# The place of a pair's four bias loads in SyncE's program, before or behind the transfers of the softmax inverses

### What is the reference?

```python
sim = einsum('bhij', q, k) + bias            # bias: 16 x 512 x 512, plus a null column
sim = where(causal_mask, neg, sim)
attn = softmax(where(mask_p, sim, neg))
out = einsum('bhij,bjd->bhid', attn, v)      # then @ Wo, layernorm, * g_out
x = x + out
```

### What was edited?

The block that waits for `neg_ok` and issues the four loads stands ahead of `inverse_out` and `inverse_in` of the same step, no longer behind them. It acts in the first batch of pairs 1 to 6. Conditions, sizes and buffers are the same.

```diff
             def body(p, par, j):
                 for b in range(B):
+                    if b == 0 and p > 0 and p + 1 < PAIRS:
+
+                        sp.wait_ge(neg_ok, NU * ordinal(p - 1, B - 1) + NU)
+                        load_bias(p + 1, 1 - par)
                     one = back(p, b, 1)
                     by_dma = one and one[0] != PAIRS - 1
                     if by_dma:
                         inverse_out(*one)
                         inverse_in(*one)
-                    if b == 0 and p > 0 and p + 1 < PAIRS:
-
-                        sp.wait_ge(neg_ok, NU * ordinal(p - 1, B - 1) + NU)
-                        load_bias(p + 1, 1 - par)
```

### What does the profiler show before the change?

The page is one execution under the profiler, slowest core; times in us unless marked ns, Lnnn a source line. Parts: engine busy times, 40 slices in busy tenths (PEclk is TensorE's granted clock), DMA queues, the critical chain, the costliest instruction groups (busy, mean ns, idle before and its releaser), DMA issues.

```text
span 196.5 us, 4184 instructions
## 1 busy us (share of the span) xinstructions
PE 185.8 (95%) x1264; PEld 145.1 (74%) x1264; DVE 163.2 (83%) x489; ACT 139.4 (71%) x386; POOL 69.3 (35%) x168
## 2 busy tenths in 40 slices
PE   7999999999999999999999999989999998998980
PEld 2687789868769687786869696767769695967750
DVE  6778777788989798979779898979798797978685
ACT  2734435468989797969697797969697886978440
POOL 7360984201450353215131602342160306021243
PEclk9999999999999999999999999999999999999995
DMA  5949900000010641092037106410930371010003
GB/s 139 230 101 310 309 14 0 2 3 0 2 57 7 151 174 57 24 270 88 3 85 243 57 3 176 149 57 19 260 106 3 102 224 58 3 55 3 0 0 108
DMA packets 20244, 17.95 MB, mean 91 GB/s; under 512 B 5877, under 2 KB 16254, under 8 KB 20222
## 3 DMA queue, kind: packets, MB, share of 16 engines
q1 hardware_dynamic: 19422, 17.29, 30.2%
q10 hardware_dynamic: 800, 0.39, 0.7%
HBM read 16.93 MB, written 0.75 MB: 90 GB/s over the span
## 4 chain that ended last, share of the span: by engine, by line
PE 85%; DVE 8%; issue 3%; ACT 2%; POOL 0%; DVEq 0%
PE bank L953 66%; PE bank L1141 17%; DVE xn L894 1%; ACT hidden L607 1%; DVE neg_s L844 1%; ACT q_both L571 1%; PE bank L1077 1%; DVE stats L882 1%; PE bank L1206 0%; PE bank L973 0%; DVE q_both L779 0%; DVE xnT_lo L787 0%; DVE hidden L694 0%; POOL rstd L394 0%; ACT xnT_hi L545 0%
## 5 line engine op out<-in xcount | busy, mean ns | idle before, releaser
L607 ACT ACTIVATE hidden<-neg_s,neg_max 128x512 f32<-128x512 f32 (+3 forms) x128 | 71.0, 555 | 16.8 <-DVE neg_max L844 15.0
L844 DVE CUSTOM_DVE_ANT_0 neg_s<-bank,bias_sb,neg_null_now 128x512 f32<-128x512 f32 (+3 forms) x128 | 65.7, 546 | 14.0 <-PE bank L953 13.6
L1141 PE MATMUL bank<-ident,hidden 128*128 128x128 f32 x320 | 48.5, 275 | 0.1
L953 PE MATMUL bank<-k_hi,q_both 128*128 128x512 f32 (+3 forms) x128 | 45.0, 357 | 2.9 <-issue 1.5
L1141 PEld LDWEIGHTS bank<-ident,hidden 128*128 128x128 f32 x320 | 36.5, 141 | 2.7 <-issue 0.4
L953 PE MATMUL bank<-probsT,v_sb 128*64 128x256 f32 (+3 forms) x264 | 38.0, 431 | 0.0
L953 PE MATMUL bank<-k_lo,q_one 65*128 65x512 f32 (+3 forms) x128 | 37.6, 324 | 0.0
L953 PEld LDWEIGHTS bank<-k_hi,q_both 128*128 128x128 f32 x128 | 24.2, 189 | 12.1 <-issue 7.2
L267 ACT ACTIVATE probsT<-bank 128x512 f32<-128x512 f32 x40 | 23.6, 590 | 10.5 <-PE bank L1141 10.1
L953 PEld LDWEIGHTS bank<-probsT,v_sb 128*64 128x64 f32 x264 | 16.4, 136 | 17.2 <-issue 15.4
L269 DVE COPY probsT<-bank 128x512 f32<-128x512 f32 x40 | 27.5, 687 | 1.5 <-PE bank L1141 0.7
(11 more groups left out here) (156 smaller groups left out, 238.6 us busy)
## 6 DMA issues: line engine op xcount, KB each, us to landing
bias_sb<-fside_16xSxS_dram SPq DMA_DIRECT2D x8, 512.0 KB, 6.3
inv_wide<-inv_dram SPq DMA_DIRECT2D x28, 128.0 KB, 2.9
bias_sb<-fside_16xSxS_dram SPq DMA_DIRECT2D x8, 384.0 KB, 4.9
bias_sb<-fside_16xSxS_dram SPq DMA_DIRECT2D x8, 256.0 KB, 4.1
bias_sb<-fside_16xSxS_dram SPq DMA_DIRECT2D x8, 128.0 KB, 3.2
wq_sb<-L_cond_Wq_dram SPq DMA_DIRECT2D x1, 512.0 KB, 3.7
wo_sb<-L_cond_Wo_dram SPq DMA_DIRECT2D x1, 512.0 KB, 8.7
out_dram<-x_sb SPq DMA_DIRECT2D x3, 128.0 KB, 1.8
```

Source lines behind the costliest of these rows:

```text
L607: nc.scalar.activation(probs[:, b, h, at_t[t]:at_t[t] + w], neg_s[:, (b + i) % 2, off:off + w], ACT.Exp, bias=neg_max[:, b, h * QT + t:h * ...
L844: nc.vector.tensor_tensor_reduce(out=neg_s[:, (b + i) % 2, off:off + w], in0=S_BANK[(b + i) % 2][:, off:off + w], in1=bias_sb[:, par, h, a ...
L953: return nc.tensor.matmul(o, a, b, start=start, stop=stop, skip_group_check=loose)
L1141: last = nc.tensor.transpose(T_BANK[(b + i) % 2][:, cols(c)], probs[:, b, h, at:at + P], ident[:])
```

### How long did it take before?

| quantity | value |
|---|---|
| median of 3 runs | 197.98 us (197.89 to 198.46) |
| profiled execution: its own time, its span | 198.24 us, 196.5 us |
| TensorE (PE) busy | 185.8 us, 95% of the span |
| VectorE (DVE), ScalarE (ACT), GpSimd (POOL) busy | 83%, 71%, 35% |
| chain that ended last: PE, DVE, "issue" | 85%, 8%, 3% |
| POOL's wait for loads of `bias_sb` | 11.5 us, 6 times |
| SyncE's wait until the inverse lies in DRAM | 14.3 us, 10 times |
| a load of `inv_wide`, from issue to landing | 2.9 us (median) |
| the four bias loads, each from its issue to landing | 3.2, 4.1, 4.9, 6.3 us (medians) |

### What happened to the run time?

The edit hardly moved the run time (-0.38%).

Timed in turn with the kernel before, the changed kernel takes 196.93 us (median of 20 runs, 196.29 to 197.66), the kernel before 197.75 us (196.48 to 200.13): a ratio of 0.9962 with a 95% interval of 0.9944 to 0.9981, so 0.75 us faster, with 0.4 to 1.1 us inside the interval. The profiled execution took 197.6 us, its span is 195.9 us.

What follows compares the result with a forecast made beforehand. TensorE in the attention, busy 95% of the span, was taken to bound the kernel. Removing 1.5 us of its idle time, perhaps 0.1 to 0.2 more, with the inverse's delay costing nothing, gave 196.5 us, range 195.8 to 198.4.

Steps and rivals of the forecast that it cites:

- The path: At pair boundaries: late bias holds GpSimd 1.94 us, masking takes 1.49 us, then q_one; TensorE idles 0.43 us.
- The gain: TensorE's idle time ahead of the scores, 1.5 us in three places, goes; perhaps 0.1 to 0.2 us more elsewhere.
- The price: The inverse, leaving at 97.68 with the bias under way until about 101, loses about 1 us by sharing queues.
- which the slack takes: The inverse, alone landed near 103.1 and used at 104.53, has 1.4 us to spare for about 1 us delay.
- The way to a slower end: In-order queues delay the inverse; VectorE, TensorE lose about 1 us in each of six pairs: about 202.5 us; slower: chance 0.17.
- the rival: The way to a slower end: in-order queues, about 1 us lost in each of six pairs; slower: chance 0.17.

### Why was the prediction right, and where its sum was off?

**The main cause.** The kernel became 0.75 us faster because the four bias loads of the next pair, issued ahead of the inverse's transfers, land before GpSimd asks for them, so that GpSimd makes `q_one` (the tiles that TensorE multiplies first in a pair) in time and TensorE does not idle ahead of a pair's first scores. Before, TensorE idled there 0.43, 0.11, 0.55 and 0.52 us at four of the boundaries. That it is `q_one`, and not the order of the transfers, was shown from both sides. With only `q_one` moved ahead of the masking on GpSimd, and the loads left where they were, the kernel took 196.95 us against 197.64 (ratio 0.9967, 0.9942 to 0.9992), about as much as the change brings, and in its trace TensorE idled at no boundary; an earlier timing of the same kernel, 196.98 us against 197.42 (0.9981, 0.9952 to 1.0011), had left it open. With the change in place and an addition of 1.89 us put in front of `q_one`, TensorE idled again at six boundaries, and at the first of them, for 0.55 us, the profile names `q_one` as what it waited for; six pairs took 107.66 us, against 107.80 before and 106.61 after the change.

**The path.** The prediction read the chain late bias, GpSimd's wait of 1.94 us, masking of 1.49 us, `q_one`, TensorE, although the profile put TensorE's idle time down to nothing ("issue"). This held: GpSimd waited 11.5 us for the bias before and not at all after, and `q_one` ended 1.47 us ahead of TensorE's start.

**The gain was mis-sized.** 196.5 us were forecast and 196.93 measured, inside the range of 195.8 to 198.4, but the gain was half of the forecast one. The prediction took 1.5 us off, plus perhaps 0.1 to 0.2, from the 197.98 us of three runs, by the idle time of one profiled execution. In the traces that part came out: six pairs had 1.8 us over the undisturbed 106.0 us. But that execution took 198.24 us, about half a microsecond more than 197.75, the median of 20 runs, and other executions of the kernel before took as little as 196.48 us. That its idle time was above the average is suggested by the kernel with only `q_one` moved on GpSimd: there the idle time was gone in both traces, and the gain was still no more than 0.4 and 0.7 us. Why the idle time differs between executions is not shown, since one profile of the kernel before is kept. The times show 0.75 us net.

**The price was put at nothing, and it was not nothing.** The prediction said that the inverse, sharing the queues with the bias, would be about 1 us later, which a slack of 1.4 us takes. In the profiled execution of the changed kernel it was hardly late at all in four of six pairs (about 2.0 to 2.1 us to DRAM). In two it took 3.63 and 3.17 us; behind the first of these VectorE waited 0.38 us, which cost that pair 0.47 us, and all six pairs together lost 0.6 us. So the step "which the slack takes" failed in one pair of six, where the inverse was 1.6 us late and not 1. This is no average either, since that execution took 197.6 us against a median of 196.93. Late inverses were not new: before the change the bias stood ahead of the inverse of a pair's second batch, which took 2.84 and 2.73 us in two pairs, and VectorE did not wait for it. In the times no price of the order shows: with `q_one` moved ahead of the masking, the kernel took 196.98 us with the loads behind the inverses and 196.99 us with the loads ahead of them. With the bias cut from 1.25 to 0.5 MB in the changed order, each inverse took about 2.0 us to DRAM and the kernel 196.47 us.

**The way to a slower end.** It was to come from queues that serve strictly in order, with a loss of about 1 us in each pair. In the pair with the inverse of 3.63 us the engines were full until about 82.2 us, 2.1 us behind its issue at 80.11, and carried a thin tail until 83.2; in the next pair they were busy until 1.5 us behind the issue, and the inverse reached DRAM after 1.98 us. The Trainium skill (DMA: Bandwidth & Descriptors, "Queues, rings and completion order") says that a DMA engine takes descriptors in the order of its ring. The trace fits that but does not show it, since the view of the engines names no transfer. Whatever the mechanism of the wait, its size was not that of the rival: a bias under way held the inverse up in two pairs and not in the other four, and the lost time was 0.47 us in one pair and not 1 us in six.

### What carries over to other kernels?

When a matmul idles with no releaser shown, look for the engine whose last row ends just before it starts: here the tile came from GpSimd 0.1 us before, and GpSimd had waited for data that this tile did not need. Moving a load earlier and moving the innocent work ahead of the wait then repair the same wait, and are not to be added up; the second puts nothing in front of the small transfers. A bulk load issued ahead of a small transfer that somebody waits for can hold the small one up (here by 1.6 us in one pair and hardly at all in four), so compare that, in the worst executions, with the slack of the small one. The idle time of one profiled execution is not the gain to expect where executions differ by more than that: the kernel before took 196.48 to 200.13 us, and the profiled execution was slower than the median.

### What did the runs show of the hardware?

The same load does not take the same time in every pair: the four issues of a bias took 1.91 us in most pairs of the changed kernel, but 2.91 and 2.70 us in the two whose inverses came late. Two issues of a return, 1.1 us as a rule, took 1.84 to 2.36 us in three kernels, for the last but one inverse that goes by DRAM, with no bias under way; the reason stays open. An operation on 128x1024 elements took 2.43 us on GpSimd as a multiplication early in the kernel, and 1.89 us as the addition of a tile to itself in the attention; why was not tried.
